# Input rows padded to 128, and fewer, larger transfers ahead of the attention stage

## The chip, the cores and the metric

The kernel runs on all 8 cores of one Trainium2 chip. Each core works alone on its share of the batch, and no core talks to another. The metric is the device time of one execution in microseconds, that of the slowest core. Bytes are decimal here (1 MB is 10^6 bytes) unless a profile row says KB, which is 1024 bytes.

## The reference

A gated cross-attention block is followed by a gated feed-forward block with ternary weights:

```
x = x + tanh(g_xattn) * attend(layernorm(x), ctx, mask)
x = x + tanh(g_ffn)   * ffn(layernorm(x), w1, w3, w2)

attend: softmax(q @ ctx.T / sqrt(512), masked) @ ctx
ffn:    (silu(h @ w1q.T) * (h @ w3q.T)) @ w2q.T,  wq = clip(round(w / mean|w|), -1, 1) * mean|w|
```

x is 32 x 100 x 512, the context 32 x 361 x 512, the mask 32 x 361; w1, w3 and w2 have a hidden size of 1365. Everything is float32.

## The kernel before

**Tiling.** A core holds 4 of the 32 batches (BC = 4), each with 100 token rows, 400 tokens in all. The 361 context rows of a batch are three chunks of at most 128 rows: 128, 128 and 105. The hidden size is 11 chunks of 128. The context comes in twice: transposed ("cT", for the scores) and in natural layout ("cn", for the readout).

**Two stages.** In the attention stage, each batch goes through layer norm, transposition (x1T), scores, softmax, transposition of the probabilities (PT), readout, residual, second layer norm and a second transposition (x2T). In the feed-forward stage, TensorE does, for all 400 tokens, 11 chunks of w1 (early parts of the first three for the first three batches only), 11 of w3, and then the product with w2. The weights' absolute sums, rounding and clipping run beside this on ScalarE and VectorE.

**What sets the order.** It is written by hand: LOAD_STEPS, PE_STEPS, DVE_STEPS and ACT_STEPS (lines 28 to 52) are the fixed orders in which SyncE issues the loads and TensorE, VectorE and ScalarE do the attention stage. An engine that waits in its list holds up all that stands behind in it. In DVE_STEPS the first steps are the statistics of x of batch 0, those of batch 1, and only then the normalisation of batch 0 and of batch 1. In PE_STEPS, the transposes of batches 0 and 1 stand ahead of the scores of batch 0, and the readout of the last batch ("last_readout") stands ahead of the x2T step of batch 2, the total of w1's sums, and the early chunks of w1.

**Loads.** All loads are issued by SyncE on one queue, in the order of LOAD_STEPS, and each piece has its own semaphore. x of a batch is one transfer of 112 rows of 2048 bytes (100 rows padded to a multiple of 16) into its quarter of the tile x_in (line 275). Natural context of a batch is two transfers: 128 rows of 4096 bytes (line 281) and a tail of 112 rows of 2048 bytes (line 282). A readout waits for both (line 564). The mask is 112 rows of 1444 bytes (line 284). The transposed context is 128 rows of 5776 bytes a batch (line 277). The weights come in pieces of 128 rows (line 271). The statistics of batch k wait for x of batch k (line 451). The reciprocal root for the layer norm is GpSimd's (line 318).

**Warm-up.** TensorE runs 25 matmuls on constants before its first real work (line 530).

Of the kernel before, what the change touches and what calls it, by code (L numbers as in the profile page):

```python
# [11 lines left out]
FP32, FP16, I16, U8 = mybir.dt.float32, mybir.dt.float16, mybir.dt.int16, mybir.dt.uint8  # L12
# [4 lines left out]
CORES = 8  # L17
P = 128
ROW_PAD = 16
EPS = 1e-5  # L20
# [7 lines left out]
LOAD_STEPS = [  # L28
# [50 lines left out]
def build_program(nc, BC, S, M, D, H):  # L79
    DC, MC, HC = D // P, -(-M // P), -(-H // P)  # L80
    m_rows = [min(P, M - m * P) for m in range(MC)]
    SR = -(-S // ROW_PAD) * ROW_PAD
    TR = -(-m_rows[-1] // ROW_PAD) * ROW_PAD
    NT = BC * S
# [18 lines left out]

    x = nc.dram_tensor("x", [BC, SR, D], FP32, kind="ExternalInput").ap()
    ctx_t = nc.dram_tensor("ctx_t", [BC, P, DC * M], FP32, kind="ExternalInput").ap()
    ctx_n = nc.dram_tensor("ctx_n", [BC, P, (MC - 1) * D], FP32, kind="ExternalInput").ap()
    ctx_tail = nc.dram_tensor("ctx_tail", [BC, TR, D], FP32, kind="ExternalInput").ap()
    mask = nc.dram_tensor("mask", [SR, BC * M], U8, kind="ExternalInput").ap()
    gates_in = nc.dram_tensor("gates", [P, 2], FP32, kind="ExternalInput").ap()
# [5 lines left out]
    def sb(name, shape, dt=FP32):  # L115
        return es.enter_context(nc.sbuf_tensor(name, shape, dt))

    def sem(name):
        return es.enter_context(nc.semaphore(name))
# [3 lines left out]
    x_in = sb("x_in", [P, BC * D])  # L123
    ctx_t_region = sb("ctx_t_region", [P, max(BC * DC * M, HC * CW)])
    ctx_n_region = sb("ctx_n_region", [P, max(BC * MC * D, HC * NT)])
# [14 lines left out]
    q_ring = sb("q_ring", [P, QRING, QSLOT * CW], I16)  # L140
    mask_in = sb("mask_in", [SR, BC * M], U8)
    bias = sb("bias", [S, BC * M])
# [24 lines left out]
    gates = sb("gates_sb", [P, 2])  # L167
# [29 lines left out]

    x_loaded = [sem(f"x_loaded{k}") for k in range(BC)]
    cT_loaded = [sem(f"cT_loaded{k}") for k in range(BC)]
# [65 lines left out]
    with es, nc.Block() as block:  # L265

        @block.sync
        def _(sp):
            def load_w(n, p):
                a, b = PIECES[n][p]  # L270
                sp.dma_start(w_raw[n][:, a * CW:b * CW], w_in[n][:, a * CW:b * CW]).then_inc(w_loaded[n][p], 16)  # L271

            def load(name, k):
                if name == "x":
                    sp.dma_start(x_in[0:SR, k * D:(k + 1) * D], x[k]).then_inc(x_loaded[k], 16)  # L275
                elif name == "cT":
                    sp.dma_start(ctx_t_region[:, k * DC * M:(k + 1) * DC * M], ctx_t[k]).then_inc(cT_loaded[k], 16)  # L277
                elif name == "cn":

                    last = ((k + 1) * MC - 1) * D  # L280
                    sp.dma_start(ctx_n_region[:, k * MC * D:last], ctx_n[k]).then_inc(cn_loaded[k], 16)  # L281
                    sp.dma_start(ctx_n_region[0:TR, last:last + D], ctx_tail[k]).then_inc(cn_loaded[k], 16)  # L282
                elif name == "mask":
                    sp.dma_start(mask_in[:, :], mask).then_inc(mask_loaded, 16)
                elif name == "gates":
                    sp.dma_start(gates[:, :], gates_in).then_inc(gates_loaded, 16)  # L286
                elif name == "w1":
                    load_w(0, k)
                elif name == "w3":
                    load_w(1, k)  # L290

            for name, k in LOAD_STEPS:
                load(name, k)

            sp.wait_ge(scores_ready, BC)
            for p in range(len(PIECES[2])):
                load_w(2, p)
            for i, (d, first, end) in enumerate(OUT_PIECES):
                sp.wait_ge(fin_ready, i + 1)
                sp.dma_start(out_t[d * P:(d + 1) * P, first:end], fin[:, d, first:end]).then_inc(stored[i], 16)  # L300
            for i in range(len(OUT_PIECES)):
                sp.wait_ge(stored[i], 16)
# [98 lines left out]
        def _(dve):  # L401
# [47 lines left out]
            def step(name, k):  # L449
                if name == "stats1":  # L450
                    dve.wait_ge(x_loaded[k], 16)
                    stats(k, rows(k), bn1, mv1, stats1)
# [75 lines left out]
        def _(pe):  # L528
# [31 lines left out]
            def readout(k, m):  # L560

                i = k % 2
                if m == 0:
                    pe.wait_ge(cn_loaded[k], 2 * 16)
                    pe.wait_ge(probT_ready, k + 1)
                    if k >= 2:
                        pe.wait_ge(x1_ready, k - 1)
                last = pe.matmul(readout_bank[i][0:S, :], probT[i][0:m_rows[m], m, :], cn[k][0:m_rows[m], m, :],  # L568
                                 start=m == 0, stop=m == MC - 1)
                if m == MC - 1:  # L570
                    last.then_inc(readout_ready, 1)
# [127 lines left out]
```

## Time and profile before

| | us |
|---|---|
| median of 2 runs | 94.28 (93.14 and 95.42) |
| the profiled execution: its own time | 93.27 |
| its span, slowest core (core 2) | 91.5 |
| spans of the other cores | 89.4 to 90.2 |
| TensorE busy in the span | 80.8 (88%) |
| VectorE busy | 52.9 (58%) |
| ScalarE busy | 48.9 (53%) |
| 16 DMA engines, share of the span in the input and output queue | 58.3% |

The span runs from the first to the last instruction of the slowest core; the execution's own time is 1.8 us longer. The slices of the page show the DMA engines at nine tenths or more from about 5 us to about 50 us, and TensorE at nine tenths or more from about 43 us to the end. TensorE's granted clock is either full (2.4 GHz, shown as 1.00) or half (1.2 GHz, shown as 0.50). Start times in the rows are microseconds from the span's start, and the second number of a timeline row is the duration.

### The profile page before, as it was taken

The page shows a single profiled execution, that of the slowest core. Times are in us where ns is not written, and L with a number is a line of the kernel's source. Part 1 is how long each engine was busy: PE and PEld are TensorE (multiplying, and loading weights), DVE is VectorE, ACT ScalarE, POOL GpSimd, SP SyncE. Part 2 cuts the span into 40 slices and gives each one's busy share as a digit, 9 for nine tenths or more (in the row PEclk, how much of TensorE's full clock was granted, in tenths as well). Part 3 has the DMA queues.
Part 4 walks back from the last instruction along what each step waited for, and adds up shares of the span by engine and source line. Part 5 has one row for each costly group of instructions (what it writes and reads, how often), then busy time and mean ns, then how long its engine had stood idle before and what let it go on. Part 6 is the DMA issues. An engine that isn't in the chain of part 4 may idle for free.

```text
span 91.5 us, 1323 instructions; the slowest of 8 cores (89.4 to 91.5 us)
## 1 busy us (share of the span) xinstructions
PE 80.8 (88%) x457; PEld 47.8 (52%) x457; DVE 52.9 (58%) x126; ACT 48.9 (53%) x84; POOL 16.0 (17%) x29
## 2 busy tenths in 40 slices
PE   5973199999999982995999999999999999999990
PEld 4751145564454541353685565555565566665570
DVE  0372166544364769129569956999949938312250
ACT  5000400452304795918699999999577789600000
POOL 4050020100020022000200000000098861900000
PEclk9998556999999998599999999999999999999999
DMA  2979999999999999999999920000000000000432
GB/s 32 237 222 254 295 309 336 324 261 257 284 311 411 331 288 322 327 337 341 327 331 310 330 106 0 7 0 0 0 0 0 0 7 0 0 0 6 157 113 90
DMA packets 5046, 16.61 MB, mean 182 GB/s; under 512 B 704, under 2 KB 1456, under 8 KB 4400
## 3 DMA queue, kind: packets, MB, share of 16 engines
q1 hardware_dynamic: 5040, 16.52, 58.3%
q8 instruction: 4, 0.07, 0.3%
q14 instruction: 2, 0.02, 0.1%
HBM read 15.70 MB, written 0.82 MB: 181 GB/s over the span
## 4 chain that ended last, share of the span: by engine, by line
PE 55%; DMA 22%; SPq 15%; DVE 2%; issue 2%; DVEq 0%
PE Ub L614 29%; DMA ctx_n_region<-ctx_tail 22%; PE Ub L636 12%; PE Rb L568 5%; PE Rb L614 4%; PE Sb L636 4%; SPq L281 4%; SPq L271 3%; SPq L275 3%; SPq L277 2%; SPq L282 2%; PE Ub L544 1%; DVE x L484 1%; DVE x2lo L495 1%; SPq L286 0%
## 5 line engine op out<-in xcount | busy, mean ns | idle before, releaser
L614 PE MATMUL Ub<-x2hi,wq 128*128 128x400 f16 (+2 forms) x88 | 25.5, 310 | 1.1 <-DVE x2lo L495 1.1
L614 PE MATMUL Ub<-x2lo,wq 128*128 128x400 f16 (+2 forms) x88 | 25.6, 310 | 0.0
L327 POOL TENSOR_TENSOR w_region<-gf,w_region 128x400 f16<-128x400 f32 x11 | 10.4, 962 | 25.5 <-ACT w_region L396 25.4
L636 PE MATMUL Ub<-w_region,w_raw 128*128 128x400 f16 (+2 forms) x88 | 12.2, 291 | 0.0
L614 PEld LDWEIGHTS Ub<-x2hi,wq 128*128 128x128 f16 x88 | 8.6, 99 | 6.4 <-DVE x2lo L495 1.2
L318 POOL TENSOR_TENSOR rs<-mv,power 100x1 f32<-100x1 f32 x8 | 4.6, 578 | 37.9 <-DVE mv L409 37.9
L614 PEld LDWEIGHTS Ub<-x2lo,wq 128*128 128x128 f16 x88 | 8.5, 98 | 4.6
L636 PEld LDWEIGHTS Ub<-w_region,w_raw 128*128 128x128 f16 x88 | 8.2, 98 | 4.4
L583 PE MATMUL Sb<-ctx_t_region,xT 128*100 128x361 f32 x16 | 7.4, 619 | 3.1 <-ACT xT L363 3.1
L568 PE MATMUL Rb<-ctx_n_region,probT 128*100 128x512 f32 (+1 forms) x12 | 7.2, 748 | 2.0 <-DMA ctx_n_region<-ctx_tail 2.0
L405 DVE BATCH_NORM_STATS2 bn<-x_in 100x6 f32<-100x512 f32 x4 | 2.8, 692 | 8.0 <-DMA x_in<-x 8.0
L346 ACT ACTIVATE wq<-w_region 128x512 f16<-128x512 f32 (+2 forms) x6 | 5.9, 985 | 2.5 <-DMA w_region<-w 2.5
L396 ACT ACTIVATE w_region<-gf 128x400 f16<-128x400 f32 x11 | 5.5, 530 | 2.8 <-DVE gf L516 2.8
L446 DVE TENSOR_SCALAR wq<-q_ring 128x1024 f16<-128x1024 int16 (+2 forms) x10 | 4.7, 473 | 3.6 <-ACT q_ring L355 3.4
L583 PEld LDWEIGHTS Sb<-ctx_t_region,xT 128*100 128x100 f32 x16 | 3.4, 224 | 5.9 <-DMA ctx_t_region<-ctx_t 3.2
L355 ACT ACTIVATE q_ring<-w_region,inv 128x1024 int16<-128x1024 f32 (+2 forms) x6 | 6.3, 1079 | 0.3 <-DVE inv L426 0.3
L355 ACT ACTIVATE q_ring<-w_raw,inv 128x1536 int16<-128x1536 f32 (+1 forms) x4 | 6.0, 1503 | 0.0
L355 ACT ACTIVATE q_ring<-ctx_t_region,inv 128x1536 int16<-128x1536 f32 (+1 forms) x4 | 5.7, 1458 | 0.2 <-DVE inv L426 0.2
L390 ACT ACTIVATE th<-Ub,c_tanh 128x400 f32<-128x400 f32 x10 | 5.8, 623 | 0.0
L530 PE MATMUL Ub<-shares 128*128 128x256 f16 x25 | 4.9, 387 | 1.0 <-POOL shares L306 1.0
L568 PE MATMUL Ub<-ctx_n_region,probT 128*100 128x512 f32 (+1 forms) x12 | 5.6, 599 | 0.0
L375 ACT ACTIVATE prob<-score,nmax 100x361 f32<-100x361 f32 x4 | 2.4, 597 | 5.5 <-DVE nmax L469 5.5
(73 smaller groups left out, 116.8 us busy)
## 6 DMA issues: line engine op xcount, KB each, us to landing
ctx_t_region<-ctx_t SPq DMA_DIRECT2D x4, 722.0 KB, 10.8
ctx_n_region<-ctx_n SPq DMA_DIRECT2D x4, 512.0 KB, 15.2
w_raw<-w SPq DMA_DIRECT2D x2, 1024.0 KB, 22.3
ctx_t_region<-w SPq DMA_DIRECT2D x2, 1024.0 KB, 21.3
w_region<-w SPq DMA_DIRECT2D x1, 1280.0 KB, 19.8
x_in<-x SPq DMA_DIRECT2D x4, 224.0 KB, 5.8
ctx_n_region<-ctx_tail SPq DMA_DIRECT2D x4, 224.0 KB, 16.6
w_region<-w SPq DMA_DIRECT2D x1, 768.0 KB, 22.2
```

The source lines that it names most:

```text
L318: pool.tensor_tensor(rs[k][:, :], mv[k][:, 1:2], power[0:S, :], ALU.pow).then_inc(done, 1)
L327: pool.tensor_tensor(glo[:, c, :], gf[c % HRING][:, :], ghi[:, c, :], ALU.subtract).then_inc(glo_ready, 1)
L346: act.activation(values, w_raw[n][:, a * CW:b * CW], ACT.Abs, accum_out=asum[:, i:i + 1]).then_inc(asum_act, 1)
L355: act.activation(q_ring[:, i % QRING, 0:(b - a) * CW], w_raw[n][:, a * CW:b * CW], ACT.Identity, scale=inv[:, n:n + 1]).then_inc(rounded, 1)
L390: act.activation(th[c % HRING][:, :], Ub[c % NU][:, 0:NT], ACT.Tanh, scale=c_tanh[:, :]).then_inc(th_ready, 1)
L396: act.activation(ghi[:, c, :], gf[c % HRING][:, :], ACT.Copy).then_inc(ghi_ready, 1)
L446: dve.tensor_scalar(wq[n][:, a * CW:b * CW], q_ring[:, i % QRING, 0:(b - a) * CW], 1.0, -1.0, ALU.min, ALU.max).then_inc(wq_ready, 1)
L530: pe.matmul(Ub[0][:, 0:2 * P], shares[:, :].bitcast(FP16)[:, 0:P], shares[:, :].bitcast(FP16), start=True, stop=True)
L568: last = pe.matmul(readout_bank[i][0:S, :], probT[i][0:m_rows[m], m, :], cn[k][0:m_rows[m], m, :], start=m == 0, stop=m == MC - 1)
L583: last = pe.matmul(score_bank[i][0:S, 0:M], xT1[i][:, c, :], cT[k][:, c, :], start=c == 0, stop=c == DC - 1)
L614: last = pe.matmul(Ub[pos % NU][:, first:end], wq[n][:, at:at + P], part[:, d, first:end], start=d == 0 and part is x2hi, stop=d == DC - 1 ...
L636: last = pe.matmul(Yb[i][:, 0:end - first], wq[2][:, at:at + P], part[:, c, first:end], start=c == 0 and part is ghi, stop=c == HC - 1 and ...
```

## The change

x of all batches becomes one array of 128 rows (28 of them zeros) with the four batches side by side. It is loaded by two transfers: batch 0 alone (128 rows of 2048 bytes), and batches 1 to 3 together (128 rows of 6144 bytes). The second stands in the load order behind the transposed context of batch 0 and the gates. The natural context of a batch, padded to 3 x 128 rows, is one transfer of 128 rows of 6144 bytes in place of two. The mask has 128 rows. The semaphores of x go from four to two, and the statistics of batches 1, 2 and 3 wait for the same one. The orders of the computing engines are as they were.

```
 LOAD_STEPS = [
-    ("x", 0), ("x", 1), ("cT", 0), ("gates", 0), ("x", 2), ("mask", 0), ("cT", 1), ("x", 3), ("cT", 2),
+    ("x", 0), ("cT", 0), ("gates", 0), ("x", 1), ("mask", 0), ("cT", 1), ("cT", 2),
     ("cT", 3), ("cn", 0), ("cn", 2), ("cn", 1), ("w1", 0), ("w1", 1), ("cn", 3), ("w1", 2), ("w1", 3),
...
-    x = nc.dram_tensor("x", [BC, SR, D], FP32, kind="ExternalInput").ap()
+    x = nc.dram_tensor("x", [P, BC * D], FP32, kind="ExternalInput").ap()
...
-    ctx_n = nc.dram_tensor("ctx_n", [BC, P, (MC - 1) * D], FP32, kind="ExternalInput").ap()
-    ctx_tail = nc.dram_tensor("ctx_tail", [BC, TR, D], FP32, kind="ExternalInput").ap()
-    mask = nc.dram_tensor("mask", [SR, BC * M], U8, kind="ExternalInput").ap()
+    ctx_n = nc.dram_tensor("ctx_n", [BC, P, MC * D], FP32, kind="ExternalInput").ap()
+    mask = nc.dram_tensor("mask", [P, BC * M], U8, kind="ExternalInput").ap()
...
                 if name == "x":
-                    sp.dma_start(x_in[0:SR, k * D:(k + 1) * D], x[k]).then_inc(x_loaded[k], 16)
+                    a, b = ((0, D), (D, BC * D))[k]
+                    sp.dma_start(x_in[:, a:b], x[:, a:b]).then_inc(x_loaded[k], 16)
...
                 elif name == "cn":
-
-                    last = ((k + 1) * MC - 1) * D
-                    sp.dma_start(ctx_n_region[:, k * MC * D:last], ctx_n[k]).then_inc(cn_loaded[k], 16)
-                    sp.dma_start(ctx_n_region[0:TR, last:last + D], ctx_tail[k]).then_inc(cn_loaded[k], 16)
+                    sp.dma_start(ctx_n_region[:, k * MC * D:(k + 1) * MC * D], ctx_n[k]).then_inc(cn_loaded[k], 16)
...
                 if name == "stats1":
-                    dve.wait_ge(x_loaded[k], 16)
+                    dve.wait_ge(x_loaded[min(k, 1)], 16)
...
                 if m == 0:
-                    pe.wait_ge(cn_loaded[k], 2 * 16)
+                    pe.wait_ge(cn_loaded[k], 16)
```

## Rows read from the trace of the kernel before

**Rows 1.** Spans and mean granted TensorE clock of three cores

```profile
core 1: 90.2 us, clock 0.962
core 2: 91.5 us, clock 0.944
core 3: 89.9 us, clock 1.000
```

**Rows 2.** The chain of waits, core 2: start us, us, what

```profile
15.43 20.58 DMA ctx_n_region<-ctx_tail
...
36.06 4.42 PE Rb L568 x6
...
42.78 1.18 PE Ub L614 x8
```

**Rows 3.** Timeline of TensorE, core 1, from its first scores to the feed-forward's first matmul

```profile
11.17 4.83 PE L583 MATMUL Sb<-ctx_t_region,xT 128*100 128x361 f32 x8 [2.17 <-ACT xT L363]
...
34.17 0.52 PE L544 MATMUL Ub<-ident,xh 100*128 100x100 f32 x4
36.33 2.82 PE L568 MATMUL Rb<-ctx_n_region,probT 128*100 128x512 f32 x6 [1.64 <-DMA ctx_n_region<-ctx_tail]
38.99 0.51 PE L544 MATMUL Ub<-ident,xh 100*128 100x100 f32 x4
...
41.46 0.29 PE L614 MATMUL Ub<-x2hi,wq 128*128 128x300 f16 x1 [1.08 <-DVE x2lo L495]
```

**Rows 4.** Busy time, granted clock, DMA share and GB/s by stage, core 2

```profile
0.00:5.00 5.00, 4.00 (x19) 2.85 (x20) 1.08 (x4) 1.28 (x1) 0.99 (x10) 1.00 0.62 136
5.00:10.00 5.00, 2.01 (x16) 1.29 (x13) 1.89 (x5) 0.00 (x0) 1.33 (x2) 0.86 0.93 251
10.00:15.00 5.00, 3.89 (x7) 2.05 (x8) 2.71 (x6) 0.99 (x3) 0.55 (x1) 0.50 1.03 322
...
20.00:25.00 5.00, 5.00 (x17) 2.29 (x16) 1.80 (x9) 1.61 (x6) 0.00 (x0) 1.00 1.06 265
25.00:30.00 5.00, 5.00 (x17) 2.29 (x16) 2.62 (x9) 1.17 (x4) 0.55 (x1) 1.00 0.99 364
```

**Rows 5.** Timeline of the load queue, core 2

```profile
4.01 1.39 SPq L275 DMA_DIRECT2D x_in<-x  x1
...
19.52 10.25 SPq L271 DMA_DIRECT2D w_raw<-w  x4
```

**Rows 6.** Timeline of VectorE, core 2

```profile
4.87 0.68 DVE L405 BATCH_NORM_STATS2 bn<-x_in 100x6 f32<-100x512 f32 x1
...
5.88 0.54 DVE L455 TENSOR_SCALAR xh<-x_in,mv,rs 100x512 f32<-100x512 f32 x1
...
11.03 0.69 DVE L405 BATCH_NORM_STATS2 bn<-x_in 100x6 f32<-100x512 f32 x1 [3.62 <-DMA x_in<-x]
...
12.79 0.55 DVE L455 TENSOR_SCALAR xh<-x_in,mv,rs 100x512 f32<-100x512 f32 x1 [0.66 <-POOL rs L318]
...
14.69 0.69 DVE L405 BATCH_NORM_STATS2 bn<-x_in 100x6 f32<-100x512 f32 x1 [0.54 <-DMA x_in<-x]
...
16.91 0.53 DVE L465 CUSTOM_DVE_ANT_0 score<-Sb,bias 100x361 f32<-100x361 f32 x1
...
36.44 0.55 DVE L491 TENSOR_SCALAR xh<-x,mv,rs 100x512 f32<-100x512 f32 x1
```

**Rows 7.** Timeline of TensorE, core 2

```profile
6.57 0.53 PE L544 MATMUL Ub<-ident,xh 100*128 100x100 f32 x4 [0.65 <-DVE xh L455]
7.46 0.56 PE L544 MATMUL Ub<-ident,xh 100*128 100x100 f32 x4 [0.37 <-DVE xh L455]
11.11 4.77 PE L583 MATMUL Sb<-ctx_t_region,xT 128*100 128x361 f32 x8 [3.08 <-ACT xT L363]
...
30.61 2.74 PE L568 MATMUL Ub<-ctx_n_region,probT 128*100 128x512 f32 x6
...
33.53 0.52 PE L544 MATMUL Ub<-ident,xh 100*128 100x100 f32 x4
```

More of the change, by code:

```diff
@@ L18 @@
 P = 128
-ROW_PAD = 16
 EPS = 1e-5
@@ L81, in build_program @@
     m_rows = [min(P, M - m * P) for m in range(MC)]
-    SR = -(-S // ROW_PAD) * ROW_PAD
-    TR = -(-m_rows[-1] // ROW_PAD) * ROW_PAD
     NT = BC * S
@@ L140, in build_program @@
     q_ring = sb("q_ring", [P, QRING, QSLOT * CW], I16)
-    mask_in = sb("mask_in", [SR, BC * M], U8)
+    mask_in = sb("mask_in", [P, BC * M], U8)
     bias = sb("bias", [S, BC * M])
@@ L195, in build_program @@
     assert FREED >= HC and NO - 1 <= NU
-    x_loaded = [sem(f"x_loaded{k}") for k in range(BC)]
+    x_loaded = [sem(f"x_loaded{i}") for i in range(2)]
     cT_loaded = [sem(f"cT_loaded{k}") for k in range(BC)]
@@ L673 @@
     M, H = ctx.shape[1], w1.shape[0]
-    BC, SR, HP = B // CORES, -(-S // ROW_PAD) * ROW_PAD, -(-H // P) * P
-    x_rows = np.concatenate([x, np.zeros((B, SR - S, D), x.dtype)], axis=1)
+    BC, HP = B // CORES, -(-H // P) * P
+    x_rows = np.concatenate([x, np.zeros((B, P - S, D), x.dtype)], axis=1).reshape(CORES, BC, P, D)
+    x_rows = np.ascontiguousarray(x_rows.transpose(0, 2, 1, 3)).reshape(CORES, P, BC * D)
     ctx_t = np.ascontiguousarray(ctx.reshape(B, M, D // P, P).transpose(0, 3, 2, 1)).reshape(B, P, -1)
-    whole = M // P * P
-    ctx_n = np.ascontiguousarray(ctx[:, :whole].reshape(B, -1, P, D).transpose(0, 2, 1, 3)).reshape(B, P, -1)
-    ctx_tail = np.concatenate([ctx[:, whole:], np.zeros((B, -M % ROW_PAD, D), ctx.dtype)], axis=1)
+    ctx_rows = np.concatenate([ctx, np.zeros((B, -M % P, D), ctx.dtype)], axis=1)
+    ctx_n = np.ascontiguousarray(ctx_rows.reshape(B, -1, P, D).transpose(0, 2, 1, 3)).reshape(B, P, -1)
     gates = np.repeat(np.stack([np.asarray(g_xattn).reshape(()), np.asarray(g_ffn).reshape(())]).reshape(1, 2), P, axis=0)
@@ L689 @@
         own = slice(core * BC, (core + 1) * BC)
-        rows = np.repeat(mask[own].reshape(1, -1), SR, axis=0)
-        in_maps.append({"x": x_rows[own], "ctx_t": ctx_t[own], "ctx_n": ctx_n[own], "ctx_tail": ctx_tail[own],
+        rows = np.repeat(mask[own].reshape(1, -1), P, axis=0)
+        in_maps.append({"x": x_rows[core], "ctx_t": ctx_t[own], "ctx_n": ctx_n[own],
                         "mask": rows, **shared})
```

## The prediction

> **What bounds the kernel now.** I read the views in this order: the cores, the chain of waits, TensorE's timeline, the stages, and then VectorE's timeline.
>
> The cores [rows 1] show seven spans close to 90 us and one of 91.5. The chain of core 2 [rows 2] shows why there is an end at all: it leaves the load queue at 15.43, waits 20.58 us for the last batch's context tail, enters the last readout at 36.06 and the feed-forward at 42.78. From there TensorE has no gap worth naming: 91.5 - 42.8 = 48.7 us, and core 1 gives the same (90.2 - 41.46). So the feed-forward is a fixed block of 48.7 us, and all that a change of the loads can do is to move its start.
>
> Core 1 [rows 3] shows that start undisturbed: last readout at 36.33, 2.8 us long, feed-forward at 41.46, which is 5.13 us later. Core 2 needed 4.42 us for the same six matmuls [rows 2], because TensorE had stood idle since 34.05 [rows 7] and its clock had fallen to half by then. This 1.6 us is the whole difference between 91.5 and the others. The slowest core is thus set by two things: when the last context lands, and whether TensorE's wait for it costs the clock.
>
> That wait is short. Core 1 ends its previous work at 34.69 and waits 1.64 us [rows 3]; core 2 ends at 34.05 and waits 2.0 [rows 7, 2]. **There is a second chain right under the first**: TensorE worked without pause from the first scores at 11.11 to 34.05, 22.9 us [rows 7]. If the scores start more than 2 us later, the transfer is no longer the bound.
>
> **The bytes.** The change adds 16 rows to each of four x parts and four tails (8 x 16 x 2048 bytes = 0.262 MB) and to the mask (16 x 1444 = 0.023 MB): 0.285 MB, all of it ahead of the last context. The busy queue moved 265 to 364 GB/s [rows 4], so this costs 0.8 to 1.1 us. I take 0.9, by the rate between two landings that I work out below. If nothing else changed, the last context would land at 36.06 + 0.9 = 37.0.
>
> Larger descriptors and full rows may give some back. The stage from 20 to 25 us, in which context and tails travel, ran at 265 GB/s, and the next one, with whole rows of 10240 and 6144 bytes, at 364 [rows 4]. The 3.1 MB of natural context would gain up to 3 us if the first rate became the second. Bounds for the landing: 34 to 37.1 us.
>
> The six issues that go away are worth nothing there: SyncE is blocked on a full queue (10.25 us for four weight pieces, 1.39 us for one part of x [rows 5]), so an issue fewer only lets it be blocked earlier.
>
> **What is moved: x of batch 1.** It was the second transfer and its statistics ran at 4.87 [rows 6]. Now it ends with x of batch 3, behind 0.739 MB of transposed context. I place landings by the bytes ahead of and including a transfer:
>
> - before, x of batch 2: 3 x 0.229 + 0.739 = 1.427 MB, seen at 11.03; x of batch 3: plus the mask's 0.162, 0.739 and 0.229 = 2.557 MB, seen at 14.69 [rows 6]. That is 1.13 MB in 3.66 us, 309 GB/s.
> - after, x of batches 1 to 3: 0.262 + 0.739 + 0.786 = 1.788 MB, so 11.03 + 0.361 / 0.309 = 12.2 us.
>
> The other bound: with 136 and 251 GB/s in the first two stages [rows 4], 1.427 MB had been moved at 8.0 us and was seen 3.0 us later; 2.557 MB at 11.9, seen 2.8 later. If full rows let the queue run at 364 GB/s from 5 us on, 1.788 MB is moved at 5 + 1.108 / 0.364 = 8.0 and seen at 11.0, or at 10.0 if the lag shrinks by a third too. I call this moment L and take 11.6, between the byte rule and the fast queue.
>
> **Who stands behind it.** The normalisation of batch 0 stands in VectorE's order behind the statistics of batch 1, so the early x of batch 0 no longer helps anybody. TensorE's first transposes wait for the former, and its first scores stand behind the transposes of batch 1. In steps from L:
>
> - statistics of batch 1, 1.0 us (4.87 to 5.88 [rows 6]), then batch 0's normalisation starts; its transposes follow 0.69 us later (5.88 [rows 6], 6.57 [rows 7]): L + 1.7
> - batch 1's normalisation starts 1.76 us after its statistics, GpSimd's power included (11.03 to 12.79 [rows 6]); its transposes 0.69 later again, 0.56 long [rows 7]: done at L + 3.0
> - first scores at L + 3.0. Before, they waited for ScalarE behind the gates' landing; that wait is over by then, since gates lie 0.8 MB ahead of x.
>
> The statistics and normalisations of batches 2 and 3 and the mask's bias now run in one row on VectorE. They end near L + 7.5, and the first maximum waits for scores that end at L + 3.0 + 4.8 = L + 7.8 at half clock. I cost them at nothing; at full clock they would be the bound instead, and hide that gain. TensorE loses its real work at 6.57 and 7.46 and has none until L + 1.7, and the clock is taken at half for the scores, as now: 4.77 us, with 0.50 granted from 10 to 15 us [rows 7, 4]. So the 22.9 us stay as they are.
>
> **The sum.** Previous work ends at E = L + 3.0 + 22.9 = L + 25.9 = 37.5. The last context is there by 37.1 at the latest, so the last readout starts at 37.5, with no idle time before it and so without core 2's loss of clock. Then 5.13 us [rows 3], plus 0.3: batch 2's second normalisation ended 3.6 us after its readout (36.99 against 33.35 [rows 6, 7]), while last readout and the work before it take 3.3, so what the wait for the context used to cover becomes visible. Feed-forward at 42.9, end at 42.9 + 48.7 = 91.6. Outside the span lie 93.27 - 91.5 = 1.8 us: 93.4. The slowest of eight was not core 2 in its landings; core 1 was 0.3 later at every mark (36.33 against 36.06). That makes **93.7 us**, 0.4 above the profiled execution and 0.6 under the median of the two runs shown.
>
> So a core of the ordinary kind loses about 1.5 us, and the slowest one gets back the 1.6 us that its clock cost. Each 1 us of L is 1 us of time, as long as E is the later one.
>
> **The rivals.**
>
> *The transfer stays the bound.* If L is 11.0 or less and the queue is no faster, the last context decides at 37.0: feed-forward at 42.1, span 90.8 to 91.1, time 92.9. With the clock lost again as in core 2, 94.5. For it: this is today's bound. Against: both chains lie within half a microsecond, and mine is the later in the middle case.
>
> *Full rows make the queue much faster.* Merged and full-row transfers would run at 364 GB/s or more from the start, x would be complete at 9.3 to 10.0 and the last context at 34 to 35. Then E is 35.2 to 35.9 and the time 91.4 to 92.1. For it: the stages [rows 4] with their rates by kind of row. Against: the first 5 us moved 136 GB/s, with the full rows of the transposed context in it, and the late x comes out of just this stretch. The Trainium skill, DMA: Bandwidth & Descriptors, section "Rules for kernel authors", asks for 128 partitions and at least 1 MiB a transfer, and SBUF — State Buffer says to use 128 partitions and one DMA where the transfer binds; by these pages this rival would be the forecast. The rates in the stages agree in direction, but no row here separates rows of 112 from small ones.
>
> *The merged x comes later still.* Its own 0.786 MB must be whole before batch 1 may start, and the mask and the next transposed context are served beside it; the lag between moved and seen would be 4.5 us in place of 2.9. L is then 13.8, E 39.7, and the time 95.9, slower by 2.8%. It decides from L = 13.0 on (95.1). For it: one of 16 shares that is late holds the whole. Against: the lag was 3.0 and 2.8 for two transfers of unlike size ahead of them.
>
> *The change does nothing*, because both chains end where they did: 93.3. That needs 0.285 MB hidden and x no later than 11.2.
>
> **How the numbers follow.** Late x on the path, as summed: 0.45. Transfer still the bound: 0.20. Fast queue: 0.17, some two thirds of it faster by over 2%. Later still: 0.15, and a little from the upper end of the first case. Nothing: 0.03. About 2% is what a measurement of this kernel can tell from no change. The time is that of the likeliest case, 93.7. The range goes down to L = 10.0 (92.1) and up to L = 13.0 (95.1). Faster by over 2% 0.12, within 2% 0.71, slower by over 2% 0.17.
>
> **What would show it.** In the changed profile: batch 1's statistics at 11 to 12.2 us and batch 0's normalisation 1 us after it; first scores near 14.5 and over 4 us long; no wait for a transfer before the last readout; that readout at 37 to 38 and under 3 us long in every core; feed-forward at 42 to 43.5; the stage from 20 to 25 us above 265 GB/s. It is wrong if the last readout still waits for the context, if VectorE gives the first maximum later than the scores end, or if the feed-forward's 48.7 us change.

## The result, and the profile after

The changed kernel takes 95.36 us (median of 11 runs, 94.17 to 96.16); the kernel before 93.46 us (10 runs, 92.82 to 95.42). The ratio is 1.018, 95% interval 1.013 to 1.023: **slower by nearly 2%** (clear of no change, not clear of the 2% that count here as a difference). The forecast was 93.7 us in a range of 92.1 to 95.1, level with the kernel before. The measured time lies just above the range.

One remark for all ratios: executions in a slower, disturbed state are left out of them, and an execution in which a single core loses its clock for 3.4 us can be counted as one of these, so medians of all executions up to 97 us stand beside the ratios below.

The profiled execution took 94.98 us. Spans and clocks of the changed kernel's cores (compare [rows 1]):

```profile
core 0: 93.2 us, clock 0.927
core 1: 92.8 us, clock 0.926
core 2: 92.5 us, clock 0.926
core 3: 90.2 us, clock 0.962
core 4: 91.1 us, clock 0.944
core 5: 92.6 us, clock 0.926
core 6: 91.2 us, clock 0.944
core 7: 92.8 us, clock 0.926
```

It is no longer one core that stands out: five are at 92.5 or more. VectorE's timeline of core 0, changed kernel (start us, duration us, what; compare [rows 6]):

```profile
6.16 0.69 DVE L399 BATCH_NORM_STATS2 bn<-x_in 100x6 f32<-100x512 f32 x1 [6.16 <-DMA x_in<-x]
...
11.61 0.70 DVE L399 BATCH_NORM_STATS2 bn<-x_in 100x6 f32<-100x512 f32 x1 [4.35 <-DMA x_in<-x]
...
12.63 0.54 DVE L449 TENSOR_SCALAR xh<-x_in,mv,rs 100x512 f32<-100x512 f32 x1
...
19.94 0.54 DVE L459 CUSTOM_DVE_ANT_0 score<-Sb,bias 100x361 f32<-100x361 f32 x1 [0.53 <-PE Sb L577]
```

The merged x is seen at 11.61, where the prediction put it (11.6), and batch 0's normalisation waits for it until 12.63. Something else is in the first row: x of batch 0, first in the queue, is seen at 6.16, against 4.48 in this core before (5.8 to 7.9 over the cores, against 3.7 to 4.8). TensorE's timeline of the same core (compare [rows 3, 7]):

```profile
14.94 4.97 PE L577 MATMUL Sb<-ctx_t_region,xT 128*100 128x361 f32 x8
...
37.20 0.52 PE L538 MATMUL Ub<-ident,xh 100*128 100x100 f32 x4
37.56 2.74 PE L562 MATMUL Rb<-ctx_n_region,probT 128*100 128x512 f32 x6
40.80 0.54 PE L538 MATMUL Ub<-ident,xh 100*128 100x100 f32 x4 [0.50 <-DVE xh L485]
...
43.06 0.29 PE L608 MATMUL Ub<-x2hi,wq 128*128 128x300 f16 x1 [0.84 <-DVE x2lo L489]
...
43.80 0.46 PE L608 MATMUL Ub<-x2lo,wq 128*128 128x300 f16 x1
44.05 0.46 PE L608 MATMUL Ub<-x2hi,wq 128*128 128x300 f16 x1
...
47.11 0.29 PE L608 MATMUL Ub<-x2hi,wq 128*128 128x300 f16 x1
47.24 0.29 PE L608 MATMUL Ub<-x2lo,wq 128*128 128x300 f16 x1
```

No wait for a transfer is left ahead of the last readout at 37.56; that readout runs at full clock. The last rows are the news. A feed-forward matmul takes 0.29 us at 43.06, 0.46 at 43.80 and 0.29 again at 47.11; the next of the same shape starts 0.25 us later at 43.80 and 0.13 later at 47.11. Busy time, granted clock (third number from the end) and GB/s of core 0 around this place, changed kernel:

```profile
40.00:43.00 3.00, 1.72 (x15) 1.26 (x14) 2.63 (x10) 2.43 (x6) 0.07 (x1) 1.00 1.01 324
43.60:46.90 3.30, 3.30 (x17) 2.20 (x15) 1.42 (x5) 1.46 (x3) 0.55 (x1) 0.50 1.03 345
47.00:50.00 3.00, 3.00 (x42) 2.61 (x41) 1.69 (x3) 2.69 (x5) 0.00 (x0) 1.00 1.02 352
```

The clock falls to half (1.2 GHz) just after the feed-forward has begun and stays there for 3.4 us (the numbers of matmuls in these stages can't be compared, as most of those from 47 us on are of a smaller shape). Before it fell, TensorE had been busy for 1.72 of 3 us, with short transposes and two waits of 0.50 and 0.84 us. This happens in cores 0, 1, 2, 5 and 7, and in each of them the feed-forward block lasts 50.1 to 50.2 us (core 0: 93.2 - 43.06). In cores 3, 4 and 6 it lasts 48.7 to 48.8, as in the kernel before, although TensorE had the same two waits there (0.44 to 0.51 and 0.84) and was busy for the same 1.7 of the 3 us ahead of the feed-forward. In the kernel before it was busy for 1.9 to 2.2 of them, in every core.

The same mark stands in the executions without a trace. In this one and in the profiled ones of x alone and of x in two arrays (below), just the cores that lost the clock here have a mean granted clock of 0.93 or less. Over all 12 executions of the changed kernel, 35 of 96 cores have it.

### The profile page after: what moved, and what is told of

It is laid out like the page before. It is cut to its first block, busy times and chain, and to the rows that moved or that the text cites. A ratio compares the mean times of both kernels' runs of the same rounds, so it can differ in the third digit from the quotient of the medians.

```text
span 93.2 us, 1317 instructions; the slowest of 8 cores (90.2 to 93.2 us)
## 1 busy us (share of the span) xinstructions
PE 81.4 (87%) x457; PEld 49.0 (53%) x457; DVE 53.0 (57%) x126; ACT 48.8 (52%) x84; POOL 16.0 (17%) x29
## 4 chain that ended last, share of the span: by engine, by line
PE 74%; DMA 10%; DVE 9%; issue 2%; SPq 1%; POOL 1%; DVEq 0%
PE Ub L608 30%; PE Ub L630 12%; DMA x_in<-x 10%; PE Sb L577 8%; PE Ub L577 5%; PE Ub L538 5%; PE Rb L608 4%; PE Sb L630 4%; PE Rb L562 3%; PE Ub L562 3%; DVE bn L399 2%; DVE x L478 2%; DVE x2lo L489 1%; DVE xh L485 1%; DVE mv L401 1%
## 5 line engine op out<-in xcount | busy, mean ns | idle before, releaser
L608 PE MATMUL Ub<-x2hi,wq 128*128 128x400 f16 (+2 forms) x88 | 26.6, 321 | 0.8 <-DVE x2lo L489 0.8
L608 PE MATMUL Ub<-x2lo,wq 128*128 128x400 f16 (+2 forms) x88 | 26.8, 321 | 0.0
L538 PE MATMUL Ub<-ident,xh 100*128 100x100 f32 x32 | 5.1, 293 | 7.5 <-DVE xh L449 7.0
L538 PEld LDWEIGHTS Ub<-ident,xh 100*128 100x128 f32 x32 | 4.1, 172 | 9.9 <-issue 8.0
L357 ACT ACTIVATE xT<-Ub 128x400 f32<-128x400 f32 x4 | 2.0, 502 | 10.6 <-PE Ub L538 10.6
L562 PE MATMUL Rb<-ctx_n_region,probT 128*100 128x512 f32 (+1 forms) x12 | 5.5, 592 | 0.0
```

The lines of the kernel that those rows point to most:

```text
L538: last = pe.transpose(t_bank(name, k)[:, j * S:(j + 1) * S], tile, ident[0:S, 0:S])
L608: last = pe.matmul(Ub[pos % NU][:, first:end], wq[n][:, at:at + P], part[:, d, first:end], start=d == 0 and part is x2hi, stop=d == DC - 1 ...
```

## The experiments

The experiments ran on four chips, and the kernel before beside each. "Median core" is the median span over all 8 cores of the executions that the medians count, which a clock loss in one core hardly moves; a loss in half of the cores does. For the changed kernel it is 91.5 us. The kernel with a longer warm-up has no ratio and is told of below.

| kernel | ratio to before (95%) | median us (before) | median core (before) |
|---|---|---|---|
| x alone changed | 1.026 (1.011 to 1.041) | 95.37 (92.86) | 91.6 (89.35) |
| merged context alone | 0.988 (0.979 to 0.997) | 91.57 (92.86) | 88.35 (89.35) |
| changed, x of batch 1 early | 1.013 (1.005 to 1.022) | 93.22 (92.86) | 89.1 (89.35) |
| changed, late waits filled | 1.015 (1.006 to 1.024) | 93.38 (92.86) | 90.9 (89.35) |
| padding alone | 0.992 (0.986 to 0.998) | 92.82 (93.35) | 88.95 (89.4) |
| late x by order alone | 0.998 (0.994 to 1.003) | 92.02 (93.35) | 89.2 (89.4) |
| merged context, wait filled | 0.992 (0.987 to 0.996) | 91.40 (93.35) | 88.8 (89.4) |
| changed, batch 0 not held up | 1.003 (0.998 to 1.009) | 92.47 (93.76) | 89.5 (89.4) |
| padding, x as one wide array | 1.032 (1.023 to 1.041) | 95.41 (93.76) | 91.05 (89.4) |
| changed, x in two arrays | 1.012 (0.998 to 1.025) | 93.95 (93.76) | 89.95 (89.4) |
| changed, row pitch 9216 bytes | 1.017 (1.003 to 1.030) | 94.13 (93.76) | 90.25 (89.4) |
| changed, pitch 9216, x of batch 1 early | 0.991 (0.987 to 0.995) | 91.38 (93.09) | 88.7 (89.2) |
| all padded, context merged, x in closed blocks | 0.989 (0.985 to 0.993) | 91.54 (93.09) | 88.35 (89.2) |
| before, wait filled | 1.004 (1.000 to 1.008) | 92.27 (93.09) | 89.8 (89.2) |
| changed, pitch 9216, late waits filled | 1.015 (1.009 to 1.020) | 93.36 (93.09) | 90.3 (89.2) |

### x alone, and the context alone

```
-    ("x", 0), ("x", 1), ("cT", 0), ("gates", 0), ("x", 2), ("mask", 0), ("cT", 1), ("x", 3), ("cT", 2),
+    ("x", 0), ("cT", 0), ("gates", 0), ("x", 1), ("mask", 0), ("cT", 1), ("cT", 2),
...
-    x = nc.dram_tensor("x", [BC, SR, D], FP32, kind="ExternalInput").ap()
+    x = nc.dram_tensor("x", [P, BC * D], FP32, kind="ExternalInput").ap()
```

> The kernel before with x alone changed: padded to 128 rows, batch 0 first, batches 1 to 3 in one transfer behind the transposed context of batch 0. Context and mask as before. Theory (late x): statistics of batch 1 at 11 to 12 us in place of about 5, no wait for a transfer ahead of the last readout, feed-forward at 42 to 43 in every core, and the clock at half for 3.4 us at the feed-forward's start in several cores; time 1.5 to 2.3% above the kernel before, all of the change's loss. Rival (the bytes and the context transfers are the loss): time within 0.5% of the kernel before.

The x part alone makes all of the loss (median 95.37, as the whole change). The merged x is seen at 11.1 to 12.5 us, the last readout waits for no transfer in any core, and four cores lose the clock at the feed-forward's start. The theory holds for this part as a whole, with a loss slightly above what was expected (2.6% by the ratio, 2.7% by the medians); which property of the new x does it is still open here.

```
-                    sp.dma_start(ctx_n_region[:, k * MC * D:last], ctx_n[k]).then_inc(cn_loaded[k], 16)
-                    sp.dma_start(ctx_n_region[0:TR, last:last + D], ctx_tail[k]).then_inc(cn_loaded[k], 16)
+                    sp.dma_start(ctx_n_region[:, k * MC * D:(k + 1) * MC * D], ctx_n[k]).then_inc(cn_loaded[k], 16)
```

> The kernel before with the natural context alone changed: one transfer of 128 rows of 6144 bytes a batch in place of two. x and mask as before. Theory (late x): last readout still ends the wait for the context; with 0.13 MB more at the old rate it would start 0.4 us later than in the kernel before, with full rows at 330 GB/s and more 1 to 2 us earlier, near 34.5, where TensorE's own work ends; time 0 to 2% below the kernel before. Rival (bytes): 0.4 us later, time up to 0.5% above.

The context part is a gain of 1.2%. A stage of core 3 of this kernel (columns as in [rows 4]):

```profile
20.00:25.00 5.00, 5.00 (x17) 2.32 (x16) 2.72 (x10) 1.11 (x3) 0.00 (x0) 1.00 1.04 349
```

and TensorE's timeline of that core:

```profile
34.52 2.82 PE L564 MATMUL Rb<-ctx_n_region,probT 128*100 128x512 f32 x6 [1.56 <-DMA ctx_n_region<-ctx_n]
```

The stage that moved 265 GB/s before [rows 4] moves 349 (over the cores 341 to 354 in place of 265 to 279), and the context lands 1.5 us earlier although it is larger: over the cores the last readout starts at 33.3 to 35.1 us in place of 35.5 to 36.3. The stage after it moves less than before (315 to 330 against 358 to 374), so the queue's gain over both is smaller than the first stage shows. In the changed kernel this gain exists (core 0 moves 325 GB/s from 20 to 25 us) but nobody waits for that transfer any more.

### Is it the place of x in the queue?

The changed kernel with x of batch 1 as a transfer of its own, in second place:

```
-    ("x", 0), ("cT", 0), ("gates", 0), ("x", 1), ("mask", 0), ("cT", 1), ("cT", 2),
+    ("x", 0), ("x", 1), ("cT", 0), ("gates", 0), ("x", 2), ("mask", 0), ("cT", 1), ("cT", 2),
```

> The changed kernel with x of batch 1 as a transfer of its own, second in the order as before; batches 2 and 3 in one transfer behind the transposed context of batch 0 and the gates. All else as changed. Theory (late x): statistics of batch 1 near 6 to 7 us, first scores near 10 to 11, feed-forward at 40 to 41, time 2% or more below the changed kernel and level with or below the kernel before. Rival (the padding and the context transfers cost the time): level with the changed kernel.

Median core 89.1, so 2.4 us are back, but the statistics of batch 1 run at 6.5 to 9.1 us, not at 5. Four cores have their first scores at 10.0 to 10.3 and four at 12.1 to 12.4, one of each two neighbours. Something other than the order delays x.

> The kernel before with the order of the loads alone changed: x of batch 0, transposed context 0, gates, x of batches 1, 2, 3, mask, and so on; rows of 112, four transfers of x, context and tail apart. Theory (late x): by the bytes ahead of it (1.197 MB) x of batch 1 is seen near 10 us, 1.5 us before the changed kernel's; first scores near 13, last readout at 36 to 37, feed-forward at 41.5 to 42.5, time 0.5 to 2% above the kernel before. Rival (merging or padding x, and not its place, is the loss): level with the kernel before.

This is the kernel before with `("x", 0), ("cT", 0), ("gates", 0), ("x", 1), ("x", 2), ("x", 3), ("mask", 0), ("cT", 1), ("cT", 2)`. The expectation fails: batch 1's statistics run at 8.3 to 9.8 us, yet the time is level (0.998). The first scores then start at 11.7 to 13.1, up to 2 us later than before, and that is just what TensorE's wait for the last context covers: it shrinks to 0 to 1.6 us. First x: 3.5 to 3.8 us. Late by order alone costs nothing that can be seen; x must be later still. In two cores of this kernel, too, the clock falls at the feed-forward's start (blocks of 50.2 and 50.1 us), so this loss does not need the merged x.

### The padding, and the array's layout

> The kernel before with all rows padded to 128 (x, mask, context tail), but every transfer and its place as before: x in four, context and tail apart. Theory (the late and merged x costs the time, full rows and larger descriptors of the context gain): x of batch 1 in time for statistics near 5 to 6 us, last readout between 35 and 37 us, time within 1% of the kernel before. If the padding alone makes the first x land late (5.8 to 7.9 us in the changed kernel, 3.7 to 4.8 before), it does so here too; rival: the first x landed late there because of its place in a wide array or the large descriptors right behind it, and lands at 3.7 to 4.8 here.

The edit is `ROW_PAD = 128`. The first x is seen at 3.5 to 4.2 us and the time falls by 0.8%. Padding is not the cause. It is rather a good part of the context's gain. A stage of core 4 of this kernel, whose context and tail are still two transfers:

```profile
20.00:25.00 5.00, 4.48 (x15) 1.98 (x14) 2.12 (x9) 1.11 (x3) 0.00 (x0) 1.00 1.01 358
```

Over the cores this stage moves 341 to 361 GB/s, as much as with the merged context, and the last readout starts at 34.6 to 36.1 us. In the kernel with x alone changed, whose tails keep 112 rows, it moves 259 to 299. The kernel with the merged context lifts it with a mask of 112 rows, and this one without merging; what both have in common is that no context transfer is of 112 rows any more. So the tail's 16 rows more, and not fewer transfers, are what lifts the rate of this stage. Merging brings the last readout forward by another 0.6 us (medians over the cores, on two chips, 35.0 and 34.4).

The same kernel with x as one array, and all transfers in their places and sizes:

```
-    x = nc.dram_tensor("x", [BC, SR, D], FP32, kind="ExternalInput").ap()
+    x = nc.dram_tensor("x", [P, BC * D], FP32, kind="ExternalInput").ap()
...
-                    sp.dma_start(x_in[0:SR, k * D:(k + 1) * D], x[k]).then_inc(x_loaded[k], 16)
+                    sp.dma_start(x_in[:, k * D:(k + 1) * D], x[:, k * D:(k + 1) * D]).then_inc(x_loaded[k], 16)
```

> The kernel with all rows padded and all transfers as before, and one thing more: x lies in device memory as one array of 128 rows of 8192 bytes (the four batches side by side), so that each of the four x transfers reads rows of 2048 bytes at a pitch of 8192 bytes in place of one closed block. New theory (the array's layout makes x land late, not its place in the queue): the first x is seen at 5.5 us or later in place of 3.5 to 4.2, and the statistics of batches 1 to 3 move later too; time 0.5% or more above the padded kernel without it. Rival (merging three batches into one transfer makes x late): the first x at 3.5 to 4.2 us, time level with the padded kernel.

**This is a cause that the prediction did not have.** The layout alone turns 0.992 into 1.032 (two chips, each against the kernel before beside it). The first two stages of core 4, and then VectorE's timeline of it, with closed blocks:

```profile
0.00:5.00 5.00, 4.00 (x25) 3.02 (x25) 1.13 (x4) 1.28 (x1) 0.99 (x10) 1.00 0.55 148
5.00:10.00 5.00, 1.55 (x11) 1.00 (x10) 2.38 (x6) 0.99 (x3) 1.34 (x2) 1.00 0.93 264
```

```profile
3.80 0.69 DVE L405 BATCH_NORM_STATS2 bn<-x_in 100x6 f32<-100x512 f32 x1 [3.80 <-DMA x_in<-x]
```

The same two views of core 4 with a wide array, rows of 2048 bytes at a pitch of 8192:

```profile
0.00:5.00 5.00, 4.00 (x19) 2.87 (x20) 0.00 (x0) 1.28 (x1) 1.00 (x10) 1.00 0.48 71
5.00:10.00 5.00, 1.52 (x8) 0.76 (x5) 2.52 (x7) 0.00 (x0) 0.99 (x2) 0.99 0.93 180
```

```profile
6.13 0.69 DVE L405 BATCH_NORM_STATS2 bn<-x_in 100x6 f32<-100x512 f32 x1 [6.13 <-DMA x_in<-x]
```

In this core the queue moves half as much in the first 5 us and two thirds in the next, with the DMA engines nearly as busy (0.48 and 0.93 against 0.55 and 0.93). Over the cores the first 5 us move 54 to 115 GB/s in place of 131 to 177; the next move 180 to 188 in three cores and 273 to 348, no less than before, in the other five. The first x is seen at 4.0 to 8.1 us, in five of eight at 6.1 or later.

> The changed kernel with x in two arrays, batch 0 (128 rows of 2048 bytes) and batches 1 to 3 (128 rows of 6144 bytes), so that each transfer reads a closed block; sizes, order and merging as changed. New theory (layout): the first x at 3.5 to 4.5 us and batch 1's statistics at 9.5 to 10.5 us in place of 11 to 12, last readout at 34.5 to 36, time 1.5 to 2.5% below the changed kernel and level with the kernel before or under it. Rival (the merged transfer's place and size): batch 1's statistics at 11 to 12 us, time within 0.7% of the changed kernel.

Here each array's rows follow each other without a gap. The first x comes at 3.7 to 4.2, batch 1's statistics at 9.3 to 11.2, median core 89.95. The starts spread somewhat beyond what was expected: the merged transfer is earlier again but still not as early as a single one (8.3 to 9.8). Five cores lose the clock at the feed-forward's start, so the time falls less than the starts. By the medians it is level with the kernel before, as expected; by the ratio (1.012, and 1.018 for the changed kernel) the two cases are not told apart.

```
-    x = nc.dram_tensor("x", [P, BC * D], FP32, kind="ExternalInput").ap()
+    x = nc.dram_tensor("x", [P, BC * D + 256], FP32, kind="ExternalInput").ap()
```

> The changed kernel with 1024 unused bytes at the end of each row of x in device memory: the rows lie 9216 bytes apart in place of 8192. Nothing else differs. If the loss is the pitch's power of two, the first x lands at 3.5 to 4.5 us and the time falls by 1.5% or more against the changed kernel; if it is that the rows are apart at all, the first x stays at 5.5 to 8 us and the time is level.

The same two views of core 4 of this kernel:

```profile
0.00:5.00 5.00, 4.00 (x19) 2.85 (x20) 1.01 (x3) 1.28 (x1) 0.99 (x10) 1.00 0.64 178
5.00:10.00 5.00, 1.34 (x8) 0.76 (x5) 0.02 (x1) 0.20 (x1) 0.55 (x1) 0.94 0.97 262
```

```profile
3.92 0.69 DVE L399 BATCH_NORM_STATS2 bn<-x_in 100x6 f32<-100x512 f32 x1 [3.92 <-DMA x_in<-x]
10.22 0.69 DVE L399 BATCH_NORM_STATS2 bn<-x_in 100x6 f32<-100x512 f32 x1 [5.20 <-DMA x_in<-x]
```

The rows are still apart, and 1024 unused bytes a row bring the rate of the first 5 us back: 178 GB/s against 89 in this core of the changed kernel, which shows it at its clearest (over the cores 109 to 178 against 86 to 114); the next 5 us are alike (262 and 264). The first x comes at 3.8 to 4.3 in all cores, batch 1 at 9.9 to 11.0. So what makes x late is the distance of 8192 bytes, not that there is one. What that is worth in time is less certain. Against the changed kernel 1.25 us of the median core come back, part of them cores that keep their clock; in the two kernels with filled waits below, which keep it everywhere at the feed-forward's start, the same change of pitch gives 0.6 (90.9 against 90.3). The medians fall from 2.0% to 0.4% above the kernel before, as expected, but the ratios, taken on different chips, are alike (1.018 and 1.017). The Trainium skill, DMA: Bandwidth & Descriptors, section "Latency and other measured facts", tells of such a loss for row pitches of 512 KiB and more at powers of two, undone by a few KiB of padding. The kind agrees; the size here is 8 KiB, undone by 1 KiB. Why this pitch is slow is not shown by these runs.

### The chain behind the late x

The changed kernel, its loads untouched, with batch 0 taken out from behind batch 1 in VectorE's and TensorE's orders:

```
-    ("stats1", 0), ("stats1", 1), ("norm1", 0), ("norm1", 1), ("stats1", 2), ("norm1", 2), ("bias", 0),
+    ("stats1", 0), ("norm1", 0), ("stats1", 1), ("norm1", 1), ("stats1", 2), ("norm1", 2), ("bias", 0),
...
-    ("x1T", 0), ("x1T", 1), ("scores", 0), ("x1T", 2), ("scores", 1), ("x1T", 3), ("PT", 0),
+    ("x1T", 0), ("scores", 0), ("x1T", 1), ("x1T", 2), ("scores", 1), ("x1T", 3), ("PT", 0),
```

> The changed kernel with the engines' orders alone altered: VectorE normalises batch 0 before it waits for x of batch 1, and TensorE does the scores of batch 0 before the transposes of batch 1. Loads as changed. Theory (batch 0 held up behind the late x of batch 1): first scores near 9.5 to 10.5 us, as soon as the transposed context of batch 0 is there, in place of 14.4 to 15; scores of batch 1 still wait for x at 11 to 12; the last readout starts 1 to 3 us earlier, time 1 to 3% below the changed kernel. Rival (the chain is bound by the later batches' x and VectorE's row of statistics): the last readout no more than 0.5 us earlier, time level with the changed kernel.

TensorE's timeline, core 2 of this kernel:

```profile
9.38 4.33 PE L577 MATMUL Sb<-ctx_t_region,xT 128*100 128x361 f32 x8 [0.69 <-ACT xT L357]
13.55 0.51 PE L538 MATMUL Ub<-ident,xh 100*128 100x100 f32 x4
15.63 0.56 PE L538 MATMUL Ub<-ident,xh 100*128 100x100 f32 x4 [1.57 <-DVE xh L449]
```

The first scores start at 9.4 to 11.9 us in place of 14.3 to 15.0, the last readout at 34.7 to 36.0 in place of 36.0 to 37.6, median core 89.5: 2 us back with the same late x. The theory of the chain holds. Some of the 2 us is clock: no core of the profiled execution loses it at the feed-forward's start, though seven of them have the two waits (0.48 to 0.50, and 0.68 to 0.84 us) ahead of it.

### The clock

```
-    ("readout", 2), ("resT", 0), ("x2T", 1), ("last_readout", 0), ("last_readout", 1), ("last_readout", 2),
-    ("x2T", 2), ("total", 0), ("resT", 1), ("resT", 2), ("up1_early", 0), ("up1_early", 1), ("x2T", 3),
+    ("readout", 2), ("resT", 0), ("x2T", 1), ("last_readout", 0), ("last_readout", 1), ("last_readout", 2), ("fill", 5),
+    ("x2T", 2), ("total", 0), ("resT", 1), ("resT", 2), ("fill", 8), ("up1_early", 0), ("up1_early", 1), ("x2T", 3),
```

> The changed kernel with matmuls on constants in TensorE's two waits after the last readout: 5 ahead of the x2T step of batch 2, 8 ahead of the first early chunk of w1. Their results are overwritten. Theory (the stretch of short transposes and waits from 40 to 43 us costs the clock at the feed-forward's start): granted clock full from 43 us on in all cores, slowest span about 1.6 us below the changed kernel's 93.2, time 1.2 to 1.8% below it. Rival (the clock falls for another reason, such as the load of the feed-forward itself): clock at half for 3.4 us in several cores as before, time level with the changed kernel or a little above.

TensorE's timeline of core 5 of this kernel:

```profile
39.79 0.71 PE L535 MATMUL Ub<-shares 128*128 128x256 f16 x5
40.45 0.53 PE L544 MATMUL Ub<-ident,xh 100*128 100x100 f32 x4
...
41.71 1.04 PE L535 MATMUL Ub<-shares 128*128 128x256 f16 x8
42.72 0.29 PE L616 MATMUL Ub<-x2hi,wq 128*128 128x300 f16 x1
```

and the stage from 43 us on in the same core:

```profile
43.00:47.00 4.00, 3.97 (x39) 2.98 (x37) 2.21 (x7) 3.17 (x6) 0.55 (x1) 1.00 0.98 347
```

The waits are filled, the clock stays at 1.00 in all eight cores from here on, the feed-forward takes 48.7 to 48.8 us in each, and the slowest core is 91.5 in place of 93.2. The median time is 0.6% above the kernel before, where the changed kernel is 2.0% above it. The ratio shows less (1.015 and 1.018), by the remark above. The executions without a trace agree: with filled waits none of 48 cores has a mean granted clock of 0.93 or less, and none of 48 with the other pitch, where the same kernels unfilled have 35 of 96 and 13 of 48. Without the idle time in the stretch of short transposes the clock is not lost; that idle time is needed for the loss. It is not enough for it, as three cores of the changed kernel, seven of the kernel with batch 0 not held up and all eight of the profiled one with a pitch of 9216 had the same waits and kept the clock. What else must come together is not shown.

> The kernel before with 20 matmuls on constants ahead of the last readout, in TensorE's wait for the last context. Theory (the idle wait costs the clock in one core or another in most runs): the last readout 2.7 to 2.8 us long in all cores, slowest core 90.2 to 90.6, and the runs draw together: highest within 1.5% of lowest, median 1% or more below the kernel before. Rival (the spread of the kernel before has another source): a spread from 91.5 to 94 as in the kernel before.

Every last readout is 2.74 us long and the slowest core is 90.3. The runs lie between 91.84 and 93.29 (1.6%) where the kernel before beside them lies between 91.2 and 93.75 (2.8%), median 0.9% lower; the ratio (1.004) and the median core (89.8 against 89.2) say that the 20 matmuls themselves delay an undisturbed core a little. The mechanism holds; both sizes were somewhat smaller than expected. The kernel before has the same weakness at another place.

> The changed kernel with 80 warm-up matmuls in place of 25, so that TensorE has work until about 12 us. Theory: the first scores run at full clock, 2.6 us in place of 4.0 to 5.0; VectorE's row of statistics then ends at 19.2 to 19.7 us, after the scores, and becomes the bound of the first maximum, so that the last readout starts 0.8 to 1.8 us earlier (35.5 to 36.3) and the time is 0.5 to 1.8% below the changed kernel. Rival (TensorE's clock before the scores does not matter, since VectorE is as late): the same start of the last readout, time level.

In the profiled execution (93.78 us) the first scores take 2.60 us in four cores, and the last readout starts at 35.3 to 36.6 against 36.0 to 37.6. But four of the six executions took 103.8 to 104.4 us, so there is no ratio. Whether the long warm-up causes this was not tested. Inconclusive as to the time.

### Putting the parts together

> The changed kernel with two things undone: the rows of x lie 9216 bytes apart in place of 8192, and x of batch 1 is a transfer of its own, second in the order. Kept: all padding, one transfer of the context a batch, batches 2 and 3 of x in one transfer. Theory (the loss is the pitch of 8192 bytes plus the late x of batch 1, and nothing else is lost): batch 1's statistics by 6 us, last readout at 33.5 to 35.5, median span over all cores 88.2 to 88.7 as with the merged context alone, time 1% or more below the kernel before. Rival (padding or merging x costs something of its own): median span 89.4 or more, as in the kernel before.

Median core 88.7, at the upper edge of what was expected, ratio 0.991, last readout at 33.9 to 35.4 with its wait for the context back, as in core 3:

```profile
34.83 2.82 PE L562 MATMUL Rb<-ctx_n_region,probT 128*100 128x512 f32 x6 [0.77 <-DMA ctx_n_region<-ctx_n]
```

With the pitch and the late x undone, nothing of the loss is left, and the change becomes a gain.

> The kernel before with all padding of the change and the context in one transfer a batch, but x in four transfers of closed blocks of 128 rows, in their places as before. Theory: padding costs nothing that can be seen; median span over all cores 88.2 to 88.7, time 1 to 2% below the kernel before. Rival (the 0.15 MB of padding in x and mask delay what comes behind): median span 0.4 us above the merged context alone, 88.8 or more.

88.35, the same as the merged context alone: x's and mask's padding costs nothing that can be seen.

> The changed kernel with rows of x 9216 bytes apart and with the matmuls on constants in the two waits after the last readout (5 and 8). Late and merged x kept. Theory (pitch, clock and late x are the three parts of the loss): batch 1's statistics at 9.9 to 11, no clock loss at the feed-forward's start, slowest core 90.3 to 91, time level with the kernel before within 0.7%. Rival: a fourth part is left, time 1% or more above it.

No clock loss at the feed-forward's start, slowest core 90.9, median 93.36 against 93.09 (+0.3%), but the ratio is 1.015. By the median the theory holds, by the ratio the rival, so this run does not decide between them. The kernel before with its own wait filled, on the same chip, is the fairest neighbour, as neither loses the clock in its filled waits: 92.27 against 93.36 us, median core 89.8 against 90.3. Some 0.5 to 1.1 us of the change's loss are thus left without pitch and clock, net of what the context gains. The kernel with this pitch and x of batch 1 early (88.7) puts that down to the late merged x; a small fourth part is not excluded.

> The kernel before with the natural context in one transfer a batch, and with 14 matmuls on constants ahead of the last readout, where TensorE waits 0 to 2 us for the context. Theory: last readout at 33.3 to 35.2 as with the merged context alone, its clock full in every core (2.8 us long), so that the slowest core is 88.5 to 89.3 and the time 2.5 to 4% below the kernel before, without the runs at 92 us. Rival (the clock falls all the same, or the extra matmuls delay the readout): time level with the merged context alone, about 1.2% below.

The last readout is 2.74 to 2.82 us long in all cores, and the 12 runs lie between 90.9 and 92.1 us. The gain is 0.8% by the ratio and 2.1% by the medians, less than expected. It beats both kernels, as do the merged context alone and the all-padded kernel with closed blocks.

## Why the prediction was wrong

**The step that failed is the fixed feed-forward block**: "the feed-forward is a fixed block of 48.7 us". It took 50.1 to 50.2 us in five of eight cores, the last of the signs that the prediction itself had named for being wrong. The last readout did run "without core 2's loss of clock", at 2.74 to 2.80 us in every core; but the loss did not go away with the wait for the context, it came behind the readout, and in five cores. That is 1.4 to 1.5 us, and with it the sum for a core like core 0 (93.4) gives 94.9 us, where the profiled execution took 94.98, and the forecast of 93.7 gives 95.1 to 95.2, where the median is 95.36. Behind the scores, the prediction priced a clock loss only at the one place where it had seen one. It added 0.3 us to a stretch that already held a wait of 1.08 us [rows 3], and did not ask what more idle time there does to the clock. Nothing in the profiled execution of the kernel before showed a loss at that place. The filled kernel showed that without the idle time it does not come.

Point by point:

- *The late x, L = 11.6.* Measured 10.9 to 11.7. The number is right partly by luck. The byte rule took the queue's first microseconds as they were (121 to 147 GB/s over the cores); in fact the pitch of 8192 bytes slowed them (86 to 114). With another pitch the same transfers come at 9.9 to 11.0, at or under the fast bound of 11.0.
- *Who stands behind it.* First scores at L + 3.0: 14.3 to 15.0 measured against 14.6. E = 37.5: the last readout starts at 35.95 to 37.56. VectorE's row is no bound in five cores. In cores 3, 4 and 6, whose scores took 3.52, 4.17 and 4.28 us, the first maximum came 0.9, 0.2 and 0.1 us after their end, as told for scores at full clock. Right in the main, and shown by the kernel that takes batch 0 out of the row.
- *The stretch from last readout to feed-forward, 5.13 + 0.3 us.* Measured 5.50 in every core: a new wait of 0.44 to 0.51, and 0.84 in place of 1.08 ahead of the feed-forward. Slightly too small.
- *The bytes.* 0.9 us for 0.285 MB was never on the path. The merged context alone lands 1.5 us earlier (last readout at 34.4 in the median of its cores), within the bounds given (34 to 37.1).
- *The six issues* at nothing: nothing in the runs speaks against it.
- *The rivals.* The fast queue exists for the context, at 325 to 353 GB/s in its stage, and is covered by the other chain; what had slowed that stage were transfers of 112 rows, not their number. The "later still" rival had the right sign and nearly the right time (95.9), with the wrong mechanism: L never reached 13.
- *The layout in device memory* was in the diff and in no step. I compared sizes, counts and places of the transfers and not the distance of their rows.

By the median core the account is: before 89.4; merged context -1.0, covered; late merged x at a pitch of 9216 +0.85 on balance (90.25), of which taking batch 1 out again gives back 1.55 (88.7); pitch +1.25 (91.5), of which 0.6 are left between the filled kernels. The terms are not clean of the clock, since it is lost in many cores of the last two, and in the cores that set the time it comes on top. What remains open is why the pitch is slow, and which cores lose the clock in a given execution.

## What to carry to other kernels

Before merging loads, look at who waits first: a piece that was early is now as late as the last byte of the whole, and in engines with a fixed order it holds up the work that had its data. Look also at the distance of the rows in device memory, not only at their length; an unused kilobyte a row can decide. And where TensorE waits between short operations ahead of a long block, cost that block at both clocks.

## What the runs showed of the hardware

- Rows of 2048 and 6144 bytes read at a pitch of 8192 bytes: first transfer seen at 5.8 to 7.9 us, 86 to 114 GB/s in the first 5 us. At a pitch of 9216: 3.8 to 4.3 us and 109 to 178 GB/s.
- With the context in transfers of 128 rows of 4096 and 112 of 2048 bytes, the stage from 20 to 25 us moved 265 to 279 GB/s; with 128 rows of each (and mask and x of 128 rows), 341 to 361; with both merged to 128 rows of 6144 bytes, 341 to 354.
- TensorE's clock fell to half during dense matmuls, 0.1 to 0.5 us after they had begun, when the 3 us before them had been busy for 1.7 us only, and stayed there for 3.4 us at a cost of 1.4 to 1.5 us. Other cores and kernels had been busy for the same 1.7 us and kept it. With thirteen matmuls in the two waits, the sixteen cores with a trace (two kernels) kept it, and none of 96 over all executions has a mean granted clock of 0.93 or less, where 48 of 144 have it without them.
